# Attention moved behind the first wide block of the shared feed-forward, with the split down weights in a room of their own

## The chip, the cores and the metric

The kernel runs on one core of one Trainium2 chip. The metric is the device time in microseconds (us) of one execution. The kernel before has a median of 164.77 us over 3 runs (164.6 to 164.9).

## The reference, cut to what matters

```python
# x: (4, 512, 128) f32, normalised per token (layernorm) to xn; result: x + attention(xn) + ffn(xn)
y = einsum('btd,dr->btr', xn, U)                          # R = 32
dist_sq = n[:, :, None] + n[:, None, :] - 2.0 * cross     # n = sum(y*y), cross = y y^T, per batch
attention = einsum('btj,bjd->btd', softmax(-dist_sq), xn)

shared = silu(xn @ sg) * (xn @ su) @ sd                   # 128 -> 1024 -> 128
# routed: rms norm, router, top 2 of 8 experts, capacity 320 slots each, tokens gathered (xg)
eout = (silu(xg @ rg) * (xg @ ru)) @ rd                   # per expert 128 -> 512 -> 128
routed = scatter of eout * weight back to the tokens
```

## The kernel before, in words

All five engines run programs that are written out by hand: the order of the lines is the order of the work on an engine, and semaphores (`wait_ge`, `then_inc`) join the engines. TensorE works in f32; most products are split in three passes (hi by hi, hi by lo, lo by hi) of 512 columns, where "hi" is the operand rounded by a copy on ScalarE and "lo" is the rest, a subtraction on VectorE.

Tokens come in B = 4 batches of 512. The feed-forward is cut in chunks of 128 hidden columns, numbered q in `ORDER`. Chunks 0 to 7 are batch 0 of the shared feed-forward, 8 to 15 batch 1, 16 to 23 batch 2, then 32 chunks of the 8 experts (4 each), then 8 of batch 3. Batches 1 and 2 are called the wide blocks (`WIDE`); chunk 8 is `FIRST`. A chunk is worked as follows (`up_chunk`, L1200): TensorE makes the gate product (3 passes, `gate_done`), then the up product (3 passes, `chunk_done`); ScalarE makes silu of the gate (`silu_chunk`, L592); VectorE multiplies it with the up product in place in PSUM (`mult_chunk`, L925). In wide blocks and experts the hidden tile is then split, `split_hi` on ScalarE (L600) and `split_lo` on VectorE (L935), and the down projection of that chunk (`down_chunk`, L1279, 3 passes) follows on TensorE three chunks later (`LAG = 3`). Before the gate of a chunk TensorE waits for the silu of the chunk two earlier, whose PSUM bank it takes; before the up product from chunk 11 on it waits for the split of the chunk three earlier (`hid_split`).

Batch 0's down projection (`down_first_block`, L1254) is plain f32 from `hid_s` and `sd`, no split. The wide blocks use `sd_hi` and `sd_lo`, the split of `sd` (a copy of 128x1024 on ScalarE, L696, and a subtraction on VectorE, L1051, `sd_split`). In the kernel before these tiles, and the first split expert down weights `rd_hi`, `rd_lo`, lie in the room of `yL` and `yR`, the operands of the attention scores, so they can be written only as the attention is done with them.

The attention comes in the kernel before between batch 0's down projection and chunk 8. Per batch, TensorE makes four score tiles of 512 columns (`scores`, L1164), ScalarE their exponentials (`exps`, L582, tile `probs`), TensorE multiplies these with the tokens in two halves of 8 matmuls (`attend`, L1177; in f32, each has two rows in the trace), and VectorE divides by the sum and adds (`add_attention`, L914). The operands are prepared per batch by `project` (TensorE), `y_hi` (three ScalarE instructions), `norms` (TensorE), `n_hi`, `n_left` (ScalarE) and `n_lo` (two VectorE instructions). ScalarE needs another function table for the exponential than for silu; a change costs an ACT_TABLE_LOAD instruction on its queue.

GpSimd scatters token rows to `slots_dram` all through this time, SyncE issues the loads of expert weights as the splits of earlier ones are done.

Of the kernel before, what the change touches and what calls it, by code (L numbers as in the profile page):

```python
# [19 lines left out]
P = 128  # L20
# [6 lines left out]
def moe_attention_kernel(nc, x_in, U_in, rw_in, rg_in, ru_in, rd_in, sg_in, su_in, sd_in, out):  # L27
# [36 lines left out]
    FIRST = at["block", WIDE[0], 0]  # L64

# [44 lines left out]
    with ExitStack() as ctx:  # L110
# [93 lines left out]
        def down_weights_of(e):  # L204
            s = e % RD
            if s < 2:
# [7 lines left out]
        hid_s = sb("hid_s", [P, CS, S])  # L214
# [7 lines left out]
        assert CS * D + 2 * CR * D <= T  # L222
        sd_hi, sd_lo = [t[:, 0:CS * D].rearrange("p (c d) -> p c d", c=CS) for t in (yL, yR)]
        rd_hi, rd_lo = [t[:, CS * D:CS * D + 2 * CR * D].rearrange("p (s c d) -> p s c d", s=2, c=CR)
                        for t in (yL, yR)]
# [20 lines left out]
        down_b = [bank[4], bank[5]]  # L246
# [291 lines left out]
        def _(act):  # L538
# [84 lines left out]
            def round_down_weights(e):  # L623
                act.wait_ge(rd_loaded[e % 2], 16 * (e // 2 + 1))
                if e >= RD:
                    act.wait_ge(parts_used, nth_split[at["expert", e - RD, CR - 1]] + 1)
                elif e >= 2:
                    act.wait_ge(y_ready, B)
                    act.wait_ge(lg_done, 1)
                C.copy(down_weights_of(e)[0], rd_raw[:, e % 2, :, :]).then_inc(rd_hi_s, 1)  # L630
# [56 lines left out]
            exps(1)  # L687
            n_left(2)
            n_hi(3)
            n_left(3)  # L690
            exps(2)
            round_weights(0, 0)
            round_weights(0, 1)
            act.wait_ge(sd_loaded, 16)
            exps(3)
            C.copy(sd_hi, sd[:, :, :]).then_inc(sd_hi_s, 1)  # L696
            for q in range(FIRST, len(ORDER)):
                kind, i, c = ORDER[q]
                if job_after(q) is not None:
                    copy_out(job_after(q))  # L700
# [3 lines left out]
                if q - 1 in nth_split:  # L704
                    split_hi(q - 1)
                if kind == "block" and i == WIDE[0]:
                    if c == 0:
                        round_down_weights(0)
                    elif c in (1, 2):
                        round_weights(1, c - 1)  # L710
                    elif c == 3:
                        round_down_weights(1)
                    elif c in (4, 5):
                        round_weights(2, c - 4)
                    elif c == 6:
                        round_down_weights(2)
# [19 lines left out]
        def _(dve):  # L736
# [177 lines left out]
            def add_attention(b, h):  # L914

                dve.wait_ge(att_done, 2 * b + h + 1)
                o = down_b[h][:, 0:2 * (D + 1)].rearrange("p (r c) -> p r c", r=2)
# [39 lines left out]
            def block_sum(b):  # L957
                if b == 0:
                    dve.wait_ge(first_down, 1)
                    source = down_b[0]  # L960
# [82 lines left out]
            add_attention(0, 0)  # L1043
            n_lo(3)
            add_attention(0, 1)
            for b in range(1, B):
                add_attention(b, 0)
                add_attention(b, 1)
                if b == B - 2:
                    dve.wait_ge(sd_hi_s, 1)  # L1050
                    V.tensor_tensor(sd_lo, sd[:, :, :], sd_hi.bitcast(F32), ALU.subtract).then_inc(sd_split, 1)  # L1051
            for q in range(FIRST, len(ORDER)):
                kind, i, c = ORDER[q]
                if q == at["block", B - 1, 0]:
                    dve.wait_ge(block_added, 1)
                mult_chunk(q)
                if q - 1 in nth_split:
                    split_lo(q - 1)
# [8 lines left out]
                if kind == "block" and i == WIDE[0]:  # L1067
                    if c < 2:
                        split_weights(0, c)
                    elif c == 2:  # L1070
                        split_down_weights(0)
                    elif c in (3, 4):
                        split_weights(1, c - 3)
                    elif c == 5:
                        split_down_weights(1)
                    else:
                        split_weights(2, c - 6)
# [25 lines left out]
        def _(pe):  # L1103
# [60 lines left out]
            def scores(b):  # L1164
# [3 lines left out]
                for j in range(TG):  # L1168
                    if b == 0:
                        pe.wait_ge(hid_ready, CS)  # L1170
                    else:
                        pe.wait_ge(prob_ready, TG * (b - 1) + j + 1)
# [3 lines left out]
            def attend(b, h):  # L1176
# [3 lines left out]
                if b >= 1:  # L1180
                    pe.wait_ge(att_added, 2 * (b - 1) + h + 1)
                elif h == 0:
                    pe.wait_ge(block_added, 1)
                else:
                    pe.wait_ge(pos_ready, 1)
                for i in range(2 * h, 2 * h + 2):
                    for j in range(TG):
                        last = M(down_b[h][:, (D + 1) * (i % 2):(D + 1) * (i % 2 + 1)],  # L1188
# [11 lines left out]
            def up_chunk(q, w_hi, w_lo, m_hi, m_lo, between=None):  # L1200
                n, up = width(q), up_bank(q)
                before = q - 3 if q < 5 else q - 2
                if q >= 3:
                    pe.wait_ge(silu_ready, before + 1)
                parts(gate_bank(q)[:, 0:n], w_hi(0), w_lo(0), m_hi, m_lo).then_inc(gate_done, 1)
# [7 lines left out]
                elif q == FIRST + 2:  # L1213
                    pe.wait_ge(att_added, 2 * B - 1)
# [39 lines left out]
            def down_first_block(tiles):  # L1254
# [4 lines left out]
                for i in tiles:  # L1259
                    last = down_tile(down_b[0][:, D * i:D * i + D], i)  # L1260
# [18 lines left out]
            def down_chunk(q):  # L1279
# [11 lines left out]
                if job == 0 and c == 0:  # L1291
                    pe.wait_ge(att_added, 2 * B)
# [23 lines left out]
            def turn_slots(e):  # L1316
                pe.wait_ge(xg_loaded[e % XB], 32 * (e // XB + 1))
                if e == 0:
                    pe.wait_ge(y_ready, B)
# [98 lines left out]
```

## Time and profile before

| | |
|---|---|
| median of 3 runs | 164.77 us (164.6 to 164.9) |
| the profiled execution | 165.43 us |
| its span in the profile | 163.6 us |
| TensorE busy | 157.4 us, 96% |
| VectorE busy | 123.5 us, 75% |
| ScalarE busy | 103.2 us, 63% |
| GpSimd busy | 77.8 us, 48% |
| granted TensorE clock | 1.00 (2.4 GHz) in every slice |

The span is what the profiler saw between the first and the last instruction of the program; 1.83 us of the execution lie around it. A busy TensorE is one with a matmul in flight, and matmuls overlap: the distance between the starts of two is what a matmul costs, not its duration.

### The profile page before, as it was taken

How to read it: one execution, taken by the hardware profiler on the slowest of the kernel's cores; microseconds unless marked ns; L12 is line 12 of the kernel's file. 1: busy time of each engine (PE TensorE's matmuls, PEld its weight loads, DVE VectorE, ACT ScalarE, POOL GpSimd, SP SyncE). 2: the span in 40 equal slices, each digit the busy share in tenths (PEclk: the TensorE clock that was granted, in tenths of full speed). 3: DMA queues.
4: the chain of work that ended last, by engine and by line, in shares of the span. 5: the costliest groups of instructions: out<-in, count | busy, mean ns of one | idle time of the engine just before them, and what ended most of it. 6: DMA issues, size and time to landing. Idle time of an engine off the chain costs nothing.

```text
span 163.6 us, 3141 instructions
## 1 busy us (share of the span) xinstructions
PE 157.4 (96%) x983; PEld 137.6 (84%) x983; DVE 123.5 (75%) x302; ACT 103.2 (63%) x216; POOL 77.8 (48%) x87
## 2 busy tenths in 40 slices
PE   6989999999999999999999999999999999999991
PEld 6957765597779998888888899999999999888991
DVE  4898969997965278999998857867877777645862
ACT  3269686519979909876875566998786576444200
POOL 7060130047777777878200000589888875465000
PEclk9999999999999999999999999999999999999999
DMA  5999999961111110643567400054131311018476
GB/s 143 286 265 136 213 285 287 345 189 49 56 50 49 49 42 23 194 135 77 178 173 224 131 0 2 1 164 109 43 105 44 83 34 34 18 40 261 109 248 195
DMA packets 26335, 20.73 MB, mean 127 GB/s; under 512 B 2285, under 2 KB 22280, under 8 KB 26320
## 3 DMA queue, kind: packets, MB, share of 16 engines
q1 hardware_dynamic: 24528, 17.89, 40.9%
q0 software_dynamic: 1792, 2.65, 5.1%
q8 instruction: 8, 0.13, 0.3%
q14 instruction: 7, 0.06, 0.1%
HBM read 12.36 MB, written 7.92 MB: 124 GB/s over the span
## 4 chain that ended last, share of the span: by engine, by line
PE 90%; DVE 6%; ACT 1%; issue 1%
PE bank L1108 14%; PE bank L1110 14%; PE bank L1109 14%; PE bank L1250 9%; PE bank L1188 9%; PE bank L1298 5%; PE bank L1296 5%; PE bank L1297 5%; PE bank L1115 4%; PE bank L1173 2%; PE bank L1161 2%; PE bank L1312 2%; PE bank L1323 2%; DVE row L803 1%; DVE xnT_lo L810 1%; PE bank L1125 1%
## 5 line engine op out<-in xcount | busy, mean ns | idle before, releaser
L597 ACT ACTIVATE silu<-bank 128x512 f32<-128x512 f32 (+1 forms) x64 | 33.2, 520 | 32.2 <-PE bank L1110 31.9
L504 POOL DMA_INDIRECT slots_dram<-row,slot_i x32 | 34.7, 1085 | 22.3 <-issue 22.3
L932 DVE TENSOR_TENSOR bank<-bank,silu 128x320 f32<-128x320 f32 (+1 forms) x48 | 27.1, 565 | 15.3 <-ACT silu L597 12.6
L523 POOL DMA_INDIRECT routed_dram<-eo,xg x24 | 23.0, 959 | 11.6 <-DVE eo L972 6.3
L938 DVE TENSOR_TENSOR hid_lo<-bank,hid_hi 128x320 fp32r<-128x320 f32 (+1 forms) x48 | 26.3, 547 | 0.0
L1108 PE MATMUL bank<-xnT_hi,sw_hi 128*128 128x512 f32 x62 | 25.0, 404 | 0.1
L1110 PE MATMUL bank<-xnT_hi,sw_lo 128*128 128x512 f32 x62 | 24.3, 392 | 0.0
L1109 PE MATMUL bank<-xnT_lo,sw_hi 128*128 128x512 f32 x62 | 24.2, 390 | 0.0
L605 ACT CAST hid_hi<-bank 128x320 fp32r<-128x320 f32 (+1 forms) x48 | 22.9, 477 | 0.0
L511 POOL TENSOR_TENSOR ew_lo<-sw_raw,ew_hi 128x1024 fp32r<-128x1024 f32 x3 | 7.2, 2416 | 23.9 <-ACT ew_hi L621 23.9
L1188 PEld LDWEIGHTS bank<-row,probs 128*128 128x128 f32 x128 | 14.8, 191 | 1.1 <-ACT probs L589 0.9
L1108 PE MATMUL bank<-xgT_hi,ew_hi 128*128 128x320 f32 x48 | 15.7, 326 | 0.0
L1250 PEld LDWEIGHTS bank<-sd,hid_s 128*128 128x128 f32 x128 | 14.7, 192 | 1.0 <-issue 0.9
L1188 PE MATMUL bank<-row,probs 128*128 128x129 f32 x128 | 15.0, 275 | 0.0
L932 DVE TENSOR_TENSOR hid_s<-bank,silu 128x512 f32<-128x512 f32 x16 | 10.8, 687 | 5.5 <-PE bank L1110 5.1
L1250 PE MATMUL bank<-sd,hid_s 128*128 128x128 f32 x128 | 14.9, 276 | 0.0
L1109 PE MATMUL bank<-xgT_lo,ew_hi 128*128 128x320 f32 x48 | 14.8, 308 | 0.0
L1110 PE MATMUL bank<-xgT_hi,ew_lo 128*128 128x320 f32 x48 | 14.8, 308 | 0.0
L1108 PEld LDWEIGHTS bank<-xnT_hi,sw_hi 128*128 128x128 f32 x62 | 11.7, 188 | 3.5 <-issue 1.4
L1110 PEld LDWEIGHTS bank<-xnT_hi,sw_lo 128*128 128x128 f32 x62 | 11.6, 188 | 2.6
L1109 PEld LDWEIGHTS bank<-xnT_lo,sw_hi 128*128 128x128 f32 x62 | 11.7, 189 | 2.1
L1298 PE MATMUL bank<-hid_hi,yR 128*128 128x512 f32 (+1 forms) x32 | 11.3, 353 | 0.0
(181 smaller groups left out, 322.8 us busy)
## 6 DMA issues: line engine op xcount, KB each, us to landing
sw_raw<-in_L_ffn_rg_dram SPq DMA_DIRECT2D x8, 256.0 KB, 2.7
sw_raw<-in_L_ffn_ru_dram SPq DMA_DIRECT2D x8, 256.0 KB, 3.1
rd_raw<-in_L_ffn_rd_dram SPq DMA_DIRECT2D x8, 256.0 KB, 3.3
routed_dram<-fill SPq DMA_DIRECT2D x1, 2048.0 KB, 11.2
routed<-routed_dram SPq DMA_DIRECT2D x8, 256.0 KB, 4.4
slots_dram<-fill SPq DMA_DIRECT2D x1, 1300.0 KB, 12.1
xg<-slots_dram SPq DMA_DIRECT2D x8, 130.0 KB, 2.2
acc<-in_L_attn_x_dram SPq DMA_DIRECT2D x4, 256.0 KB, 4.0
```

The costliest lines, as they stand in the source:

```text
L504: G.indirect_dma_start(slots_dram, bass.IndirectOffsetOnAxis(slot_i[:, k, t:t + 1], 0), row[:, t, 0:RW], None, bounds_check=E * CAP - 1, o ...
L523: G.indirect_dma_start(routed_dram, bass.IndirectOffsetOnAxis(xg[0:n, e % XB, r, 1:2].bitcast(I32), 0), eo[0:n, e % 2, r, :], None, bounds ...
L597: C.activation(silu[:, q % 2, 0:n], gate_bank(q)[:, 0:n], ACT.Silu).then_inc(silu_ready, 1)
L605: C.copy(hid_hi[:, w % PARTS, 0:n], up_bank(q)[:, 0:n]).then_inc(hid_hi_s, 1)
L932: V.tensor_tensor(hid, up[:, 0:n], silu[:, q % 2, 0:n], ALU.mult).then_inc(hid_ready, 1)
L938: V.tensor_tensor(hid_lo[:, w % PARTS, 0:n], up_bank(q)[:, 0:n], hid_hi[:, w % PARTS, 0:n].bitcast(F32), ALU.subtract).then_inc(hid_split, 1)
L1108: M(o, w_hi, m_hi, start=True, stop=False)
L1109: M(o, w_hi, m_lo, start=False, stop=False)
L1110: return M(o, w_lo, m_hi, start=False, stop=True)
L1188: last = M(down_b[h][:, (D + 1) * (i % 2):(D + 1) * (i % 2 + 1)], probs[:, b % 2, j, P * i:P * i + P], xn_ones[:, TG * b + j, :], start=(j ...
L1250: last = M(o, hid_s[:, c, P * i:P * i + P], sd[:, c, :], start=(c == 0), stop=(c == CS - 1))
L1298: M(sums_b[:, 0:n], w_lo, hid_hi[:, w % PARTS, 0:n], start=False, stop=close).then_inc(parts_used, 1)
```

## The change

On TensorE, the block of `scores(1)` to `attend(3, 1)` is taken from before chunk 8 and put before chunk 16 (`SECOND`). `norms(3)` goes behind chunk 8. `scores(0)` stays where it was. On ScalarE and VectorE the exponentials 1 to 3, the additions of the attention and the split weights are put in other places accordingly: the rest of the norms' work (`n_left`, `n_hi`, `n_lo`), the split of `sd` and that of the expert weights now lie between the chunks of the first wide block. `sd_hi`, `sd_lo`, `rd_hi` and `rd_lo` have their own place, which is that of `hid_s`, free from batch 0's down projection (`first_down`) until the last block. The attention's halves go to banks 6 and 4 (`att_b`) where they went to 4 and 5. The core of the diff:

```diff
+        with ExitStack() as room:
+            hid_s = room.enter_context(nc.sbuf_tensor("hid_s", [P, CS, S], F32))
+        sd_hi, sd_lo = sb("sd_hi", [P, CS, D], F32R), sb("sd_lo", [P, CS, D], F32R)
+        rd_hi, rd_lo = sb("rd_hi", [P, 2, CR, D], F32R), sb("rd_lo", [P, 2, CR, D], F32R)
-        down_b = [bank[4], bank[5]]
+        down_b = bank[4]
+        att_b = [bank[6], bank[4]]
...
 # ScalarE
-            exps(1)
-            n_left(2)
-            n_hi(3)
-            n_left(3)
-            exps(2)
-            round_weights(0, 0)
-            round_weights(0, 1)
-            act.wait_ge(sd_loaded, 16)
-            exps(3)
-            C.copy(sd_hi, sd[:, :, :]).then_inc(sd_hi_s, 1)
             for q in range(FIRST, len(ORDER)):
                 kind, i, c = ORDER[q]
+                if q == SECOND:
+                    split_hi(q - 1)
+                    exps(1)
+                    round_weights(2, 0)
+                    exps(2)
+                    round_weights(2, 1)
+                    exps(3)
+                    round_down_weights(2)
...
                 if kind == "block" and i == WIDE[0]:
                     if c == 0:
+                        n_left(2)
+                        n_hi(3)
+                    elif c == 1:
+                        act.wait_ge(first_down, 1)
+                        C.copy(sd_hi[:, :, :], sd[:, :, :]).then_inc(sd_hi_s, 1)
+                    elif c == 2:
+                        n_left(3)
+                    elif c == 3:
+                        round_weights(0, 0)
...
 # VectorE
-            add_attention(0, 0)
-            n_lo(3)
-            add_attention(0, 1)
-            for b in range(1, B):
-                add_attention(b, 0)
-                add_attention(b, 1)
...
             for q in range(FIRST, len(ORDER)):
                 kind, i, c = ORDER[q]
+                if q == SECOND:
+                    split_lo(q - 1)
+                    split_down_weights(1)
+                    for b in range(B):
+                        add_attention(b, 0)
+                        if b in (1, 2):
+                            split_weights(2, b - 1)
+                        add_attention(b, 1)
                 mult_chunk(q)
...
                 if kind == "block" and i == WIDE[0]:
+                    if c == 1:
+                        n_lo(3)
                     elif c == 2:
+                        dve.wait_ge(sd_hi_s, 1)
+                        V.tensor_tensor(sd_lo[:, :, :], sd[:, :, :], sd_hi[:, :, :].bitcast(F32), ALU.subtract).then_inc(sd_split, 1)
...
 # TensorE
+                if q == FIRST:
+                    pe.wait_ge(prob_ready, TG)
...
                 elif q == FIRST + 2:
-                    pe.wait_ge(att_added, 2 * B - 1)
+                    pe.wait_ge(block_added, 1)
+                elif q == SECOND:
+                    pe.wait_ge(att_added, 2 * B)
...
-            for b in range(B):
-                if b + 1 < B:
-                    scores(b + 1)
-                attend(b, 0)
-                if b == 0:
-                    norms(3)
-                attend(b, 1)
             for q in range(FIRST, len(ORDER)):
                 kind, i, c = ORDER[q]
+                if q == SECOND:
+                    attend(0, 0)
+                    scores(1, range(3))
+                    attend(0, 1)
+                    scores(1, range(3, TG))
+                    for b in range(1, B):
+                        if b + 1 < B:
+                            scores(b + 1)
+                        attend(b, 0)
+                        attend(b, 1)
+                if q == FIRST + 1:
+                    norms(3)
```

ScalarE before, from the end of `y_hi(3)` (`yR` from PSUM) on: it goes straight to the exponentials of batch 1, and its table change and silu come much later.

```order
L567 CAST yR<-bank 96x512
L589 ACTIVATE probs<-bank 128x512 [waits score_done] x4
L579 ACTIVATE yL<-norm_parts,first_two,last_two 4x512 [waits norm_split]
L574 CAST norm_parts<-bank 4x512 [waits yL_ready,y_ready,n_done]
L579 ACTIVATE yL<-norm_parts,first_two,last_two 4x512 [waits norm_split]
```

ScalarE now, at the same place: L583 is `n_left`, L578 `n_hi`, L601 silu, L609 `split_hi`, L716 the rounded `sd`.

```order
L571 CAST yR<-bank 96x512
L601 ACT_TABLE_LOAD [waits hid_ready]
L601 ACTIVATE silu<-bank 128x512 [waits gate_done]
L583 ACTIVATE yL<-norm_parts,first_two,last_two 4x512 [waits norm_split]
L578 CAST norm_parts<-bank 4x512 [waits yL_ready,y_ready,n_done]
L601 ACTIVATE silu<-bank 128x512 [waits hid_ready,gate_done]
L609 CAST hid_hi<-bank 128x512 [waits hid_ready]
L716 CAST sd_hi<-sd 128x1024 [waits first_down]
L601 ACTIVATE silu<-bank 128x512 [waits hid_ready,gate_done]
```

The table load stands directly behind `y_hi(3)`, and between the silu of chunks 8, 9 and 10 stand two norm instructions, one split and the rounded `sd`.

VectorE before, around the subtraction that makes `sd_lo`: it lies between additions of the attention, seven instructions ahead of the first product of a wide chunk (L932).

```order
L1051 TENSOR_TENSOR yR<-sd,yL 128x1024 [waits sd_hi_s]
L919 RECIPROCAL rden<-bank 128x2 [waits att_done]
L921 SCALAR_TENSOR_TENSOR acc<-bank,rden,acc 128x128 [waits dve_step]
L921 SCALAR_TENSOR_TENSOR acc<-bank,rden,acc 128x128
...
L932 TENSOR_TENSOR bank<-bank,silu 128x512 [waits chunk_done,silu_ready]
```

VectorE now, from the products of chunks 8 and 9 (L943) on: L949 is `split_lo`, L918 and L922 are `n_lo(3)`, L1080 is `sd_lo`.

```order
L943 TENSOR_TENSOR bank<-bank,silu 128x512 [waits chunk_done,silu_ready] x2
L949 TENSOR_TENSOR hid_lo<-bank,hid_hi 128x512 [waits hid_hi_s]
L918 SCALAR_TENSOR_TENSOR norm_parts<-norm_parts,minus_lo,bank 4x512 [waits nhi_ready]
L922 TENSOR_SCALAR yR<-norm_parts,first_two,last_two 4x512 [waits norm_split]
L943 TENSOR_TENSOR bank<-bank,silu 128x512 [waits chunk_done,silu_ready]
L949 TENSOR_TENSOR hid_lo<-bank,hid_hi 128x512 [waits hid_hi_s]
L1080 TENSOR_TENSOR sd_lo<-sd,sd_hi 128x1024 [waits sd_hi_s]
```

`sd_lo` now comes behind the product and the split of chunks 10 and 9 in the first wide block.

TensorE now, from the gate of chunk 11 to the first down projection of a wide chunk: the three L1118 to L1120 rows are first the gate, then the up product.

```order
L1118 MATMUL bank<-xnT_hi,sw_hi 128x512 [waits silu_ready,xnT_ready]
L1119 MATMUL bank<-xnT_lo,sw_hi 128x512
L1120 MATMUL bank<-xnT_hi,sw_lo 128x512
L1118 MATMUL bank<-xnT_hi,sw_hi 128x512 [waits hid_split]
L1119 MATMUL bank<-xnT_lo,sw_hi 128x512
L1120 MATMUL bank<-xnT_hi,sw_lo 128x512
L1315 MATMUL bank<-hid_hi,sd_hi 128x512 [waits hid_split,slots_ready,sd_split]
```

The matmul that waits for `sd_split` stands behind chunk 11, in a queue in which nothing passes it.

## Rows read from the trace of the kernel before

**Rows 1.** The page, part 1: busy time, share of span, instructions.
```profile
PE 157.4 (96%) x983; PEld 137.6 (84%) x983; DVE 123.5 (75%) x302; ACT 103.2 (63%) x216; POOL 77.8 (48%) x87
```

**Rows 2.** Busy time by stretch: stretch, length, PE, PEld, DVE, ACT, POOL, clock, DMA.
```profile
18.00:160.00 142.00, 141.67 (x873) 124.55 (x871) 108.53 (x228) 93.72 (x196) 71.40 (x64) 1.00 0.39 114
...
153.00:160.00 7.00, 7.00 (x65) 6.97 (x63) 4.95 (x9) 0.00 (x0) 0.00 (x0) 1.00 0.64 189
```

**Rows 3.** Timeline of TensorE: start, duration, engine, line, tile, count.
```profile
41.65 0.40 PE L1110 MATMUL bank<-xnT_hi,U_lo 128*96 128x512 f32 x1
...
44.84 1.02 PE L1161 MATMUL bank<-ysq,half 32*4 32x512 f32 x2
...
60.18 0.48 PE L1108 MATMUL bank<-xnT_hi,sw_hi 128*128 128x512 f32 x1
...
60.96 0.40 PE L1108 MATMUL bank<-xnT_hi,sw_hi 128*128 128x512 f32 x1
...
65.73 0.39 PE L1296 MATMUL bank<-hid_hi,yL 128*128 128x512 f32 x1
...
67.80 0.39 PE L1296 MATMUL bank<-hid_hi,yL 128*128 128x512 f32 x1
```

**Rows 4.** Timeline of ScalarE.
```profile
28.72 0.60 ACT L597 ACTIVATE silu<-bank 128x512 f32<-128x512 f32 x1 [0.79 <-PE bank L1110]
29.34 1.28 ACT L679 ACT_TABLE_LOAD   x1
30.64 0.21 ACT L679 ACTIVATE e<-m 128x16 f32<-128x16 f32 x1
...
39.00 2.03 ACT L589 ACTIVATE probs<-bank 128x512 f32<-128x512 f32 x4
41.05 0.81 ACT L579 ACTIVATE yL<-norm_parts,first_two,last_two 4x512 fp32r<-4x512 f32 x1
41.97 0.58 ACT L574 CAST norm_parts<-bank 4x512 fp32r<-4x512 f32 x1
42.58 0.59 ACT L565 ACTIVATE ysq<-bank 32x512 f32<-32x512 f32 x1
...
43.53 0.57 ACT L567 CAST yR<-bank 96x512 fp32r<-96x512 f32 x1
...
54.59 1.07 ACT L696 CAST yL<-sd 128x1024 fp32r<-128x1024 f32 x1
...
62.53 0.60 ACT L597 ACTIVATE silu<-bank 128x512 f32<-128x512 f32 x1 [0.27 <-PE bank L1110]
63.02 0.58 ACT L605 CAST hid_hi<-bank 128x512 fp32r<-128x512 f32 x1
```

**Rows 5.** Timeline of VectorE.
```profile
47.59 0.76 DVE L907 SCALAR_TENSOR_TENSOR norm_parts<-norm_parts,minus_lo,bank 4x512 fp32r<-4x512 f32 x1 [1.15 <-ACT norm_parts L574]
48.38 0.55 DVE L911 TENSOR_SCALAR yR<-norm_parts,first_two,last_two 4x512 fp32r<-4x512 f32 x1
...
57.62 1.22 DVE L1051 TENSOR_TENSOR yR<-sd,yL 128x1024 fp32r<-128x1024 f32 x1
...
60.67 0.61 DVE L921 SCALAR_TENSOR_TENSOR acc<-bank,rden,acc 128x128 f32<-128x128 f32 x2
...
63.28 0.70 DVE L932 TENSOR_TENSOR bank<-bank,silu 128x512 f32<-128x512 f32 x1
63.89 0.68 DVE L938 TENSOR_TENSOR hid_lo<-bank,hid_hi 128x512 fp32r<-128x512 f32 x1
```

**Rows 6.** Timeline of all engines near 138 us: a silu, and who waited.
```profile
137.81 0.44 ACT L597 ACTIVATE silu<-bank 128x320 f32<-128x320 f32 x1 [0.57 <-PE bank L1110]
...
138.32 0.50 DVE L932 TENSOR_TENSOR bank<-bank,silu 128x320 f32<-128x320 f32 x1 [0.43 <-ACT silu L597]
```

**Rows 7.** The chain that ended last: start, length, work.
```profile
53.27 7.15 PE bank L1188 x64
...
153.02 7.16 PE bank L1250 x64
```

More of the change, by code:

```diff
@@ L64, in moe_attention_kernel @@
     FIRST = at["block", WIDE[0], 0]
+    SECOND = at["block", WIDE[1], 0]
     SPLIT = [q for q, (kind, i, _) in enumerate(ORDER) if kind == "expert" or i in WIDE]
@@ L218, in moe_attention_kernel @@
         assert CS == 2 * TG and B % 2 == 0
[L222 to L225, printed above, removed]
         turned_out = sb("turned_out", [P, S])
@@ L703, in _ @@
                     copy_out(len(JOBS) - 1)
-                if q - 1 in nth_split:
+                if q - 1 in nth_split and q != SECOND:
                     split_hi(q - 1)
@@ L707, in _ @@
                     if c == 0:
+                        n_left(2)
+                        n_hi(3)
+                    elif c == 1:
+                        act.wait_ge(first_down, 1)
+                        C.copy(sd_hi[:, :, :], sd[:, :, :]).then_inc(sd_hi_s, 1)
[3 more added lines that the diff above has]
+                        round_weights(0, 0)
+                    elif c == 4:
+                        round_weights(0, 1)
                         round_down_weights(0)
-                    elif c in (1, 2):
-                        round_weights(1, c - 1)
-                    elif c == 3:
+                    elif c in (5, 6):
+                        round_weights(1, c - 5)
+                    else:
                         round_down_weights(1)
[L713 to L716, printed above, removed]
                 elif kind == "block" and i == EARLY - 1:
@@ L1042, in _ @@
             y_lo(3)
-            add_attention(0, 0)
-            n_lo(3)
-            add_attention(0, 1)
-            for b in range(1, B):
-                add_attention(b, 0)
-                add_attention(b, 1)
-                if b == B - 2:
-                    dve.wait_ge(sd_hi_s, 1)
-                    V.tensor_tensor(sd_lo, sd[:, :, :], sd_hi.bitcast(F32), ALU.subtract).then_inc(sd_split, 1)
             for q in range(FIRST, len(ORDER)):
                 kind, i, c = ORDER[q]
-                if q == at["block", B - 1, 0]:
-                    dve.wait_ge(block_added, 1)
+                if q == SECOND:
[6 more added lines that the diff above has]
+                        add_attention(b, 1)
                 mult_chunk(q)
-                if q - 1 in nth_split:
+                if q - 1 in nth_split and q != SECOND:
                     split_lo(q - 1)
@@ L1162, in norms, with scores @@
                   ).then_inc(n_done, 1)
-            def scores(b):
+            def scores(b, js=range(TG)):
                 pe.wait_ge(y_ready, b + 1)
                 pe.wait_ge(yL_ready, b + 1)
-                for j in range(TG):
+                for j in js:
                     if b == 0:
                         pe.wait_ge(hid_ready, CS)
+                    elif b > 1:
+                        pe.wait_ge(prob_ready, TG * (b - 1) + j + 1)
+                    elif j < 2:
+                        pe.wait_ge(hid_ready, SECOND)
+                        pe.wait_ge(hid_split, nth_split[SECOND - 2] + 1)
                     else:
-                        pe.wait_ge(prob_ready, TG * (b - 1) + j + 1)
+                        pe.wait_ge(hid_split, nth_split[SECOND - 1] + 1)
                     M(bank[j][:, :], yL[0:3 * R + 4, S * b + P * j:S * b + P * j + P],
@@ L1259, in down_first_block @@
                 for i in tiles:
-                    last = down_tile(down_b[0][:, D * i:D * i + D], i)
+                    last = down_tile(down_b[:, D * i:D * i + D], i)
                 if TG - 1 in tiles:
```

31 lines of the change are left out of this document (15 added, 16 removed).

## The prediction

> **What bounds the kernel now.** I read the busy times first: TensorE is busy 157.4 of 163.6 us [rows 1], so everything else matters only where it makes TensorE wait. The second view is the busy time by stretch: from 18 to 160 us TensorE is busy 141.67 of 142.00 us at full granted clock [rows 2]. What it loses there in idle time is 0.33 us, and that is all which a better order could give back in this stretch. A busy TensorE can still be a slow one, so I looked at the distance of the matmuls. In the wide block the six passes of a chunk and the three of a down projection repeat every 67.80 - 65.73 = 2.07 us [rows 3], 0.23 us a pass of 512 columns. In the attention 64 rows take 7.15 us, 0.112 us each, and the plain f32 down projection at the end takes 7.16 us for 64 [rows 7], in a stretch where ScalarE and GpSimd do nothing at all [rows 2]. So the attention runs at the pace of the same kind of matmul that nobody disturbs. TensorE is the bound, and it has no stall here that a move could remove.
>
> **What the change does to TensorE's own work.** It moves instructions and adds none. The attention after chunk 15 costs what it cost before chunk 8, and the norms behind chunk 8 likewise. The sum for TensorE's work is 0. What is left is whether the instructions it waits for now come in time, and here the order has changed for the worse. I follow the first wide block in its new place, by the starts of this trace. Up to the end of project(3) nothing is moved, so the clock times of before hold until there.
>
> TensorE, undisturbed: the last pass of project(3) starts at 41.65 [rows 3], the gate of chunk 8 at 41.9 or so. Six passes of 0.228 end at 43.3, norms(3) takes until 44.2 (busy 1.02, some 0.95 to the next start [rows 3]), chunk 9 until 45.6, chunk 10 until 47.0, chunk 11 until 48.3. At 48.3 the first down projection of a wide chunk would start.
>
> ScalarE: n_left(1), n_hi(2) and the three instructions of y_hi(3) are at the same place as before; the last starts at 43.53 and ends at 44.10 [rows 4]. Before, exponentials followed, with the table already there. Now a table load follows: 1.28 us, and the next instruction starts 1.30 after its start [rows 4]. So the silu of chunk 8 starts at 45.4 and ends at 46.0 (duration 0.60 [rows 4]). n_left(2) follows 0.49 after its start, n_hi(3) 0.92 after that (41.05 to 41.97), the silu of chunk 9 another 0.6 (41.97 to 42.58) [rows 4]: 47.4 to 48.0. Then split_hi(8) at 47.9, the rounded sd at 48.4 (1.07 [rows 4]), the silu of chunk 10 at 49.45, ending 50.05, split_hi(9) at 49.95.
>
> VectorE starts a product 0.07 after its silu (137.81 + 0.44 to 138.32 [rows 6]). Product 8 at 46.1, product 9 at 48.1; the distance to what follows is 0.61 (63.28 to 63.89 [rows 5]): split_lo(8) at 48.7, done at 49.35. Then n_lo(3), two instructions, 0.79 and 0.57 (47.59 to 48.38, and 0.55 long [rows 5]): until 50.65. Product 10 until 51.25, split_lo(9) until 51.85, and only then sd_lo, 1.22 [rows 5]: done at 53.07.
>
> TensorE against this: the gate of chunk 10 needs silu 8: 46.07 where it could start at 45.6, a loss of 0.45. The gate of chunk 11 needs silu 9: 48.05 where 47.45 was possible, 0.6 more. The up product of chunk 11 takes the bank of product 8 and needs split_lo(8): 49.45 for 48.75, 0.7 more; it is through at 50.15. The first down projection needs sd_split: 53.15, 3.0 more. Sum of the four: 53.15 - 48.3 = **4.85 us**. Behind the last wait all of chunk 12 is queued, and everything after it.
>
> From there the engines keep up: a chunk is 2.07 us on TensorE, ScalarE has at most four instructions of 0.5, VectorE three of 0.61 and once four, and the wait has given both a lead of some 2 us. Chunk 12 starts at 53.85, and the attention at 62.1 where it would have been 57.2.
>
> In the attention's new place, by its start A: VectorE's last product ends near A + 0.6, split_hi(15) at A + 1.2, then the second added table load to A + 2.5, three exponentials of 0.51 (2.03 for four [rows 4]) to A + 4.05. The fourth score tile is made at A + 4.35 and its exponential ends at A + 5.3; score tile 3 of batch 2 could start at A + 5.3. Likewise score tile 2 of batch 1 needs split_lo(15), which ends near A + 2.4, and could start at A + 2.3. I charge **0.2 us** for both, between 0 and 0.6. Batches 2 and 3 have a lead: 2.03 of exponentials and a cast in some 4.5 us. The third table load falls in the last 3 us of the attention, when ScalarE has nothing to do, so it costs nothing; if that cover were gone, 1.3.
>
> After the attention the up product of chunk 16 takes bank 4, in which attend(3, 1) left its result, and waits for the last addition. In the trace chunk 8 starts its gate at 60.18 and its up product at 60.96, and the addition runs from 60.67 to 61.28 [rows 3, 5]: with 0.07 to 0.1 for the semaphore 61.36, a loss of **0.4 us**. Before, that up product went to bank 1 and the wait was two chunks later.
>
> The rest costs nothing. sd_hi needs first_down, which stands on TensorE's queue ahead of project(3) and so is done by 41.65 [rows 3]. The weights of experts 0 and 1 are still split in the first wide block, which now comes earlier, so SyncE, which waits for them, issues the next loads no later; those of expert 2 are split in the attention, on engines that wait there, and are needed only behind batch 2. GpSimd's scatter is not touched, and TensorE asks for its slots 5 us later. The last 3.4 us, behind the last matmul, move as a whole.
>
> Sum: 4.85 + 0.2 + 0.4 = 5.45 us. This execution had a span of 163.6 and 165.43 us in all, 0.66 above the median of 164.77. Against the median that gives **170.2 us**. The bounds of the four waits come from the same rows: with 0.47 in place of 0.6 behind n_hi and no semaphore time they sum to 4.3, with 0.1 at each of ten hand-overs in the two chains and VectorE slowed by ScalarE's traffic to its longest rows, to 5.8. With the other two terms the likeliest case has 169.1 to 171.5.
>
> **A rule against the change, of the table load.** The trace has 1.30 us from the start of a load to the start of the next instruction, and the silu ahead of it had ended 0.02 before, at 28.72 + 0.60 [rows 4]. The Trainium skill, "ScalarE: Activation LUTs", section "What ACT_TABLE_LOAD costs", counts a drain of 1.38 us on top of a load of 1.28, so 2.66 for each change of function set. By that both table loads which are on the path would be 1.36 longer, and the sum as an estimate 8 us. The trace shows no such drain, and I go by the trace.
>
> **The rivals.**
> First, the clock. TensorE would stand idle for 3.0 us, with three shorter gaps ahead. In the 142 us up to 160 it is idle for 0.33 us in all, at a granted clock of 1.00 [rows 2], so no row shows what happens. If the clock fell to the lower level of 1.2 GHz, passes of 0.23 us would take 0.46, and each us at that level would cost half of itself. Between none of the block and the 8.3 us of work in chunks 12 to 15 at the lower level the loss is 0 to 8.3; I take two chunks of work, 4.1 us more: 174.3. The Trainium skill, "TensorE: Matmul & The Clock Gate", section "HAM oscillation — how this bites in real kernels", says that waits between bursts of matmuls let the clock fall and have it paid again each time; by that rule this case would be the likelier. Chance 0.12.
>
> Second, shorter waits: if ScalarE or VectorE can take the sd split ahead of what I think holds it, the wait for sd_split shrinks to what sd_hi itself allows: 48.4 + 1.07 + 1.22 = 50.7, and TensorE loses 2.4 in the four waits. That gives 164.77 + 2.4 + 0.6 = 167.8. Both engines work in the order written, and the order has product 10 and split_lo(9) ahead of sd_lo, so this asks for something that the profile speaks against. Chance 0.08.
>
> Third, the other side: the attention is slow where it is and would run faster between the wide blocks. Its 128 rows take 14.3 us at 0.112. If work on other engines or on the memory held them back, they would gain in the new place; to break even they would have to come down by 5.45 / 128 = 0.043 to 0.07 us each. For it: ScalarE and GpSimd are both busy around it. Against it: 64 rows of the same size at the same 0.112 with those engines idle [rows 2, 7]. At 0.06 the time would be 163.5. Chance 0.04.
>
> Fourth, the move does what it says and nothing waits: ScalarE's lead is such that the two norm instructions and the sd split are off TensorE's path. Then the time stays at 164.8. It would need ScalarE free by 4 us earlier, and its queue up to 44.1 is that of before. Chance 0.03.
>
> **How the numbers follow.** The likeliest case has 0.73, with 170.2. The rivals have 0.12, 0.08, 0.04 and 0.03. The range from 168.5 to 172.5 holds the likeliest case nearly whole and the smaller half of the clock's; it leaves out a long fall of the clock, the shorter waits and the other side, together about 0.2. Slower by over 0.2% (0.33 us, about what a measurement of this kernel can tell from no change): 0.93, the likeliest, the clock and the shorter waits. Within 0.2%: 0.03, the fourth. Faster: 0.04, the third.
>
> **What would show it.** In the profile of the changed kernel TensorE has idle time between 46 and 54 us, the longest stretch, near 3 us, in front of the first down projection of a wide chunk (bank<-hid_hi,sd_hi), and VectorE's sd_lo ends just before it near 53. ScalarE has an ACT_TABLE_LOAD near 44 and no idle time from there to about 52. The up product of chunk 16 has a gap of 0.4 behind the attention. The attention's rows still stand 0.112 apart. If TensorE has no gap there, or sd_lo ends by 49, the prediction is wrong; if the gap is there and the granted clock behind it is below 1.00, the first rival holds.

## The result and the profile after

The changed kernel takes 172.41 us (median of 10 runs, 172.19 to 173.94) against 164.83 us for the kernel before (10 runs, 164.6 to 165.44). The ratio is 1.0473 with a 95% interval of 1.0442 to 1.0504. The ratio goes by the means, 172.74 and 164.93 us. The forecast was 170.2 us, and the direction and the place of the loss were right, but the time lies at the upper end of the range that was given, 172.5: the median just inside it, the time by the ratio beyond it (1.0473 x 164.83 = 172.63). The profiled execution took 173.93 us, with a span of 172.1 for 163.6 before. Of the twelve executions of the changed kernel eight took 172.2 to 173.0 us at a mean granted clock of 0.987 to 0.990 and four, the profiled one among them, 173.5 to 173.9 us at 0.978 to 0.980.

The order of reading is that of the prediction. First the page of the changed kernel, busy times and the granted clock in 40 slices of the span:

```profile
PE 161.7 (94%) x983; PEld 138.9 (81%) x983; DVE 123.8 (72%) x302; ACT 106.2 (62%) x218; POOL 75.4 (44%) x87
...
PEclk9999999999995699999999999999999999999999
```

Against [rows 1] the instructions are the same in number, and TensorE is busy for 161.7 us where it was busy for 157.4. Idle time explains a longer span, but not more busy time: in two slices the clock is not that of before, and the slow passes below make up 2.4 of these 4.3 us. Then TensorE's waits in the changed kernel, in total, times and longest (us); of before there was none between 20 and 152 us:

```profile
PE bank L1315 <- DVE sd_lo L1080: 3.0, 1, 3.0
...
PE bank L1118 <- ACT silu L601: 0.7, 2, 0.5
PE bank L1118 <- DVE hid_lo L949: 0.4, 1, 0.4
...
PE bank L1118 <- DVE acc L932: 0.2, 1, 0.2
```

These are the four waits that the prediction named in the first wide block, and the one in front of chunk 16. Their times, from the timeline of TensorE in the changed kernel:

```profile
41.66 0.40 PE L1120 MATMUL bank<-xnT_hi,U_lo 128*96 128x512 f32 x1
...
46.16 0.47 PE L1118 MATMUL bank<-xnT_hi,sw_hi 128*128 128x512 f32 x1 [0.21 <-ACT silu L601]
...
48.30 0.47 PE L1118 MATMUL bank<-xnT_hi,sw_hi 128*128 128x512 f32 x1 [0.52 <-ACT silu L601]
...
49.67 0.50 PE L1118 MATMUL bank<-xnT_hi,sw_hi 128*128 128x512 f32 x1 [0.43 <-DVE hid_lo L949]
...
53.63 0.79 PE L1315 MATMUL bank<-hid_hi,sd_hi 128*128 128x512 f32 x1 [2.99 <-DVE sd_lo L1080]
...
55.07 0.63 PE L1118 MATMUL bank<-xnT_hi,sw_hi 128*128 128x512 f32 x1
55.50 0.63 PE L1119 MATMUL bank<-xnT_lo,sw_hi 128*128 128x512 f32 x1
...
58.81 0.39 PE L1118 MATMUL bank<-xnT_hi,sw_hi 128*128 128x512 f32 x1
59.04 0.39 PE L1119 MATMUL bank<-xnT_lo,sw_hi 128*128 128x512 f32 x1
...
75.50 7.31 PE L1203 MATMUL bank<-row,probs 128*128 128x129 f32 x64
82.57 0.48 PE L1118 MATMUL bank<-xnT_hi,sw_hi 128*128 128x512 f32 x1
```

In the kernel before chunk 16 starts here:

```profile
74.67 0.39 PE L1108 MATMUL bank<-xnT_hi,sw_hi 128*128 128x512 f32 x1
```

Project(3) ends as in [rows 3]. The reader is to see two things. The first down projection starts at 53.63, for 53.15 in the forecast and 48.3 without waits: the waits cost 5.3 us. Behind it the passes stand 0.43 us apart (55.07, 55.50) until 58.81, and from there 0.23 as before. The 12 passes from 53.63 to 58.81 (a down projection, chunk 12, a down projection) take 5.18 us, and at the old distance they take 2.76, by 0.69 + 2.07. That is another 2.4 us, and the stretches of the changed kernel show why (stretch, length, PE, PEld, DVE, ACT, POOL, granted clock, DMA):

```profile
50.00:52.00 2.00, 0.64 (x3) 0.19 (x1) 1.90 (x4) 1.95 (x4) 1.53 (x2) 0.96 0.10 33
52.00:54.00 2.00, 0.37 (x1) 0.38 (x2) 2.00 (x3) 1.23 (x3) 1.55 (x2) 0.50 0.20 67
54.00:56.00 2.00, 2.00 (x6) 1.52 (x6) 0.77 (x2) 0.00 (x0) 1.40 (x2) 0.50 0.10 33
```

The clock fell to the lower level, 1.2 GHz, while TensorE stood idle, and stayed there until 58.6. In the stretch from 52 to 54 VectorE is busy all the time: it makes sd_lo there. Chunk 16 starts at 82.57 for 74.67 before, 7.90 later, of which 5.3 are waits, 2.4 the clock, and the rest, 0.2, lies in the attention. The 2.4 us belong to an execution with the longer fall; the four runs with it take some 1.5 us more than the other eight. Of the 8.5 us of the span another 0.35 is the wait of chunk 16's up product, and the last 0.25 comes later.

### The profile page after: what moved, and what is told of

The parts are those of the page before. It is cut to its first block, busy times and chain, and to the rows that moved or that the text cites. A ratio compares the mean times of both kernels' runs of the same rounds, so it can differ in the third digit from the quotient of the medians.

```text
span 172.1 us, 3147 instructions
## 1 busy us (share of the span) xinstructions
PE 161.7 (94%) x983; PEld 138.9 (81%) x983; DVE 123.8 (72%) x302; ACT 106.2 (62%) x218; POOL 75.4 (44%) x87
## 4 chain that ended last, share of the span: by engine, by line
PE 65%; DVE 14%; DMA 9%; ACT 6%; issue 4%; POOLq 1%; SPq 1%; DVEq 0%; POOL 0%; ACTq 0%
PE bank L1118 10%; PE bank L1120 9%; PE bank L1119 9%; PE bank L1203 7%; PE bank L1315 5%; DMA routed_dram<-eo,xg 4%; PE bank L1316 4%; PE bank L1317 4%; PE bank L1125 4%; PE bank L1269 3%; DMA routed<-routed_dram 3%; DVE hid_lo L949 2%; DVE bank L943 2%; PE bank L1188 2%; DMA xg<-slots_dram 1%
## 5 line engine op out<-in xcount | busy, mean ns | idle before, releaser
L601 ACT ACTIVATE silu<-bank 128x512 f32<-128x512 f32 (+1 forms) x64 | 33.1, 520 | 36.7 <-PE bank L1120 36.5
L943 DVE TENSOR_TENSOR bank<-bank,silu 128x320 f32<-128x320 f32 (+1 forms) x48 | 27.2, 566 | 22.3 <-ACT silu L601 14.8
L508 POOL DMA_INDIRECT slots_dram<-row,slot_i x32 | 32.3, 1009 | 22.3 <-issue 22.3
L1118 PE MATMUL bank<-xnT_hi,sw_hi 128*128 128x512 f32 x62 | 26.0, 420 | 1.5 <-ACT silu L601 0.7
L949 DVE TENSOR_TENSOR hid_lo<-bank,hid_hi 128x320 fp32r<-128x320 f32 (+1 forms) x48 | 26.3, 548 | 0.1
L1120 PE MATMUL bank<-xnT_hi,sw_lo 128*128 128x512 f32 x62 | 24.8, 401 | 0.0
L1119 PE MATMUL bank<-xnT_lo,sw_hi 128*128 128x512 f32 x62 | 24.7, 398 | 0.0
L609 ACT CAST hid_hi<-bank 128x320 fp32r<-128x320 f32 (+1 forms) x48 | 22.9, 476 | 0.2 <-DVE bank L943 0.2
L1118 PEld LDWEIGHTS bank<-xnT_hi,sw_hi 128*128 128x128 f32 x62 | 12.0, 194 | 7.4 <-issue 3.8
L1118 PE MATMUL bank<-xgT_hi,ew_hi 128*128 128x320 f32 x48 | 15.7, 326 | 0.0
L1120 PE MATMUL bank<-xgT_hi,ew_lo 128*128 128x320 f32 x48 | 14.8, 308 | 0.0
L943 DVE TENSOR_TENSOR hid_s<-bank,silu 128x512 f32<-128x512 f32 x16 | 10.8, 687 | 5.5 <-PE bank L1120 5.1
L1120 PEld LDWEIGHTS bank<-xnT_hi,sw_lo 128*128 128x128 f32 x62 | 11.9, 192 | 2.7
L593 ACT ACTIVATE probs<-bank 128x512 f32<-128x512 f32 x16 | 8.3, 597 | 2.3 <-PE bank L1188 2.3
```

Source lines behind the costliest of these rows:

```text
L508: G.indirect_dma_start(slots_dram, bass.IndirectOffsetOnAxis(slot_i[:, k, t:t + 1], 0), row[:, t, 0:RW], None, bounds_check=E * CAP - 1, o ...
L601: C.activation(silu[:, q % 2, 0:n], gate_bank(q)[:, 0:n], ACT.Silu).then_inc(silu_ready, 1)
L609: C.copy(hid_hi[:, w % PARTS, 0:n], up_bank(q)[:, 0:n]).then_inc(hid_hi_s, 1)
L943: V.tensor_tensor(hid, up[:, 0:n], silu[:, q % 2, 0:n], ALU.mult).then_inc(hid_ready, 1)
L949: V.tensor_tensor(hid_lo[:, w % PARTS, 0:n], up_bank(q)[:, 0:n], hid_hi[:, w % PARTS, 0:n].bitcast(F32), ALU.subtract).then_inc(hid_split, 1)
L1118: M(o, w_hi, m_hi, start=True, stop=False)
```

## The experiments

The theory after the result: one chain through ScalarE's and VectorE's queues makes sd_lo late, TensorE waits for it, and the idle time lets the clock fall. The first rival is that the slow passes have a cause of their own. The second is that another wait would hold the first wide block anyway. The kernels fill and norms_late start from the changed kernel, sd_first from norms_late, sd_first_bank7 from sd_first and dve_light from sd_first_bank7; the three idle ones start from the kernel before.

**fill: the clock alone.**

```diff
+                if q == FIRST + 3:
+                    pe.wait_ge(y_ready, 3)
+                    for _ in range(28):
+                        M(bank[6][:, 0:P], ones_bf[:, :], ones_bf[:, :], start=True, stop=True)
                 for p in chunks_down(q):
                     down_chunk(p)
```

> The changed kernel with 28 bf16 matmuls of 128 columns of ones into an unused bank ahead of the first down projection of a wide chunk, where TensorE stood idle for 2.99 us; every wait stays. Theory (the wait for sd_lo and, on top of it, a fall of TensorE's clock to 1.2 GHz that the idle time brings): the wait stays near 53.6 us on TensorE, but the clock keeps 1.00 behind it, chunk 12 to 13 stand 0.23 us a pass, and the time falls by 1.3 to 2.4 us to 170.0 to 171.1. Rival (the slow passes have another cause, such as the split operands in their new place): passes of 0.43 us behind the wait as before, 172.4 us.

Measured: 170.92 us (170.73 to 171.17), ratio to before 1.0361 (1.0331 to 1.0390), mean granted clock 0.999 to 1.00 in its four runs, where the twelve runs of the changed kernel have 0.978 to 0.990. TensorE in this kernel:

```profile
50.39 1.74 PE L1407 MATMUL bank<-ones_bf 128*128 128x128 bf16 x28
53.53 0.50 PE L1315 MATMUL bank<-hid_hi,sd_hi 128*128 128x512 f32 x1 [1.40 <-DVE sd_lo L1080]
53.87 0.39 PE L1316 MATMUL bank<-hid_lo,sd_hi 128*128 128x512 f32 x1
54.10 0.40 PE L1317 MATMUL bank<-hid_hi,sd_lo 128*128 128x512 f32 x1
```

The down projection waits for sd_lo until the same time (53.53), and nothing useful was added, yet the kernel is 1.5 us faster. The passes behind the wait stand 0.23 apart. So the slow passes were the clock, and the clock fell because TensorE had nothing to do. What is left, 170.92, is what the prediction priced at 170.2 without the clock.

**norms_late: four instructions out of the chain.**

```diff
 # ScalarE
                     if c == 0:
-                        n_left(2)
-                        n_hi(3)
...
                     elif c == 3:
+                        n_left(2)
+                        n_hi(3)
                         round_weights(0, 0)
 # VectorE
-                    if c == 1:
-                        n_lo(3)
...
+                    elif c == 3:
+                        n_lo(3)
```

> The changed kernel with n_left(2), n_hi(3) and n_lo(3) moved behind chunk 11 and n_left(3) behind chunk 12, so that they no longer stand ahead of sd_hi and sd_lo. Theory (one chain through ScalarE's and VectorE's queues holds sd_lo): sd_lo ends 2.1 us earlier, at 51.4 us instead of 53.58, TensorE's idle time in front of the first down projection is 2.4 us and its waits sum to 3.0 for 5.2; the time is 168.2 to 170.3, the lower end if the clock then stays at 1.00. Rival (the table load alone holds the block): the waits fall by less than 0.5 us, 172 us.

Measured: 170.56 us (169.25 to 170.67), ratio 1.0310 (1.0259 to 1.0360).

```profile
51.45 0.50 PE L1313 MATMUL bank<-hid_hi,sd_hi 128*128 128x512 f32 x1 [2.28 <-DVE sd_lo L1076]
...
52.25 0.40 PE L1116 MATMUL bank<-xnT_hi,sw_hi 128*128 128x512 f32 x1
52.48 0.57 PE L1117 MATMUL bank<-xnT_lo,sw_hi 128*128 128x512 f32 x1
52.85 0.63 PE L1118 MATMUL bank<-xnT_hi,sw_lo 128*128 128x512 f32 x1
```

The wait ends at 51.45 where 51.4 was expected, so the chain is as described, and the rival on record, the table load alone, falls. The gain in time is 1.85 of the 2.2 us by which the wait ends earlier; the median lies 0.3 above the upper end of what was expected. In the profile the clock still fell, after an idle time of 2.28 us, and it fell 1 us after TensorE had begun to work again. Of the four runs two have a mean clock of 0.989 and 0.990 (170.56 and 170.67 us) and two of 1.00. These two took 169.25 and 170.57 us, so the clock is not all that sets this kernel's runs apart; the rest was not traced.

**sd_first: sd_lo ahead of product 10.**

```diff
-                    if c == 2:
+                    if c == 1:
                         dve.wait_ge(sd_hi_s, 1)
                         V.tensor_tensor(sd_lo[:, :, :], sd[:, :, :], sd_hi[:, :, :].bitcast(F32), ALU.subtract).then_inc(sd_split, 1)
```

> As the kernel before it, and sd_lo also stands one chunk earlier on VectorE, ahead of product 10 and split_lo(9). Theory: sd_lo ends near 49.6 us, TensorE is idle for 0.6 us in front of the first down projection, its waits in the first wide block sum to 1.2 (0.45 of them from the table load), the clock stays at 1.00 in the whole span, and the time is 166.6 to 167.2. Rival (the attention between the wide blocks costs by itself, or the clock falls at any gap): 168.5 or more.

Measured: 169.34 us (169.16 to 169.68), ratio 1.0257 (1.0229 to 1.0285), clock 1.00. The wait for sd_lo ends at 49.65 and costs 0.58, as expected, but the time is 2 us too long for the theory and lies where the rival had put it. The rival named two causes. The clock is not one, since idle times of 0.58 and 0.83 us left it at 1.00. TensorE's waits in this kernel show where the time went:

```profile
PE bank L1186 <- DVE hid_lo L947: 1.2, 2, 0.8
PE bank L1313 <- DVE sd_lo L1076: 0.6, 1, 0.6
...
PE bank L1116 <- DVE hid_lo L947: 0.3, 1, 0.3
```

The longest wait is a new one: the scores of batch 1 (L1186), at 62.25 and 63.36, for the last splits of the first wide block, whose banks they take. The prediction had said that the engines keep up from chunk 12 on, since the wait for sd_lo gives them a lead of 2 us. Here the wait was gone, and so was the lead. VectorE in this kernel, near the end of the block:

```profile
56.62 0.70 DVE L941 TENSOR_TENSOR bank<-bank,silu 128x512 f32<-128x512 f32 x1 [0.81 <-ACT silu L601]
...
60.22 0.68 DVE L953 TENSOR_TENSOR ew_lo<-sw_raw,ew_hi 128x512 fp32r<-128x512 f32 x1
...
61.43 0.68 DVE L947 TENSOR_TENSOR hid_lo<-bank,hid_hi 128x512 fp32r<-128x512 f32 x1
62.02 0.68 DVE L953 TENSOR_TENSOR ew_lo<-sw_raw,ew_hi 128x512 fp32r<-128x512 f32 x1
62.62 0.68 DVE L947 TENSOR_TENSOR hid_lo<-bank,hid_hi 128x512 fp32r<-128x512 f32 x1
```

From 56.62 on it works without a gap, and subtractions of expert weights that nobody waits for stand between the splits that the scores wait for. New theory: VectorE has more to do in the first wide block than TensorE gives it time for. But just ahead, at 56.62, VectorE itself had waited 0.81 us for a silu, so ScalarE has a part in its lateness.

**sd_first_bank7: the bank of the attention's second half.**

```diff
-        att_b = [bank[6], bank[4]]
+        att_b = [bank[6], bank[7]]
...
-                elif q == SECOND:
-                    pe.wait_ge(att_added, 2 * B)
...
                 if job == 0:
-                    pe.wait_ge(y_ready, B)
+                    pe.wait_ge(att_added, 2 * B)
```

> As the kernel before it, and the attention's second half goes to bank 7 in place of bank 4, so that the up product of chunk 16 does not wait for the last addition. Theory: the gap of 0.35 us in front of that product goes, and the time falls by 0.3 to 0.4 us against the kernel before it: 166.2 to 166.8. Rival (the engines are late there anyway, as the split of chunk 13): no difference within 0.1 us.

Measured: 168.74 us (168.59 to 169.20), ratio 1.0232 (1.0201 to 1.0264), 0.6 below sd_first; the lowest runs of the two are 168.59 and 169.16. The time expected, 166.2 to 166.8, was counted from the theory of sd_first and fell with it; the step is what this run tests. The wait in front of chunk 16's up product is no longer in the list of TensorE's waits, so the step of 0.4 in the prediction was a real one. The profiles show no cause for the other 0.2, and the runs of the two kernels overlap at 169.2.

**dve_light: three subtractions out of the block.**

```diff
 # VectorE, at SECOND
-                    split_down_weights(1)
                     for b in range(B):
                         add_attention(b, 0)
+                        if b == 0:
+                            split_down_weights(0)
+                            split_weights(1, 0)
                         if b in (1, 2):
                             split_weights(2, b - 1)
                         add_attention(b, 1)
+                        if b == 0:
+                            split_weights(1, 1)
+                            split_down_weights(1)
 # VectorE, in the first wide block
-                    elif c == 6:
-                        split_down_weights(0)
-                        split_weights(1, 0)
-                    elif c == 7:
-                        split_weights(1, 1)
```

> As sd_first_bank7, and three subtractions on VectorE (the two of expert 1's weights and the one of expert 0's down weights) are moved from the first wide block into the attention behind it, where VectorE waits. Theory (the wait that sd_first took away came back because VectorE has more work in the first wide block than TensorE, so the last splits come late): the waits of the scores on hid_lo, 0.84 and 0.41 us, and that of chunk 15, 0.29, go, and the time falls from 168.74 by 1.2 to 1.7 us to 167.0 to 167.6. Rival (ScalarE, which makes the rounded half first, is what comes late there): the waits stay within 0.3 us and so does the time, 168.4 to 168.8.

Measured: 167.31 us (167.21 to 168.55), ratio 1.0127 (1.0094 to 1.0160). TensorE's waits in this kernel, in total, times and longest (us):

```profile
PE bank L1116 <- ACT silu L601: 0.7, 2, 0.5
PE bank L1311 <- DVE sd_lo L1081: 0.6, 1, 0.6
...
PE bank L1116 <- DVE hid_lo L947: 0.3, 1, 0.3
```

The waits of the scores are gone and the time is as expected, so VectorE's subtractions were what held the scores. One part was wrong: the wait of chunk 15 (0.3) stayed, and there it is ScalarE that comes late. Its queue, VectorE's and TensorE's in this kernel:

```profile
55.54 0.81 ACT L583 ACTIVATE yL<-norm_parts,first_two,last_two 4x512 fp32r<-4x512 f32 x1
...
57.01 0.70 DVE L941 TENSOR_TENSOR bank<-bank,silu 128x512 f32<-128x512 f32 x1 [0.81 <-ACT silu L601]
...
58.35 0.50 PE L1116 MATMUL bank<-xnT_hi,sw_hi 128*128 128x512 f32 x1 [0.30 <-DVE hid_lo L947]
```

The first row is n_left(3), which norms_late had put behind chunk 12. The silu of chunk 13 stands behind it on ScalarE (56.38); VectorE stands idle for 0.81 us until that silu is there, makes the product and then the split that chunk 15's up product waits for. Moving VectorE's work could not remove this. Of the 0.7 us for silu in the list, 0.21 is the table load's, in front of chunk 10 (at 46.44), and 0.45 is a wait at 14.90 in batch 0's part, which the change doesn't touch.

**idle_long, idle_short, idle_longer: idle time in the kernel before.** Nothing is moved; the first down projection of a wide chunk waits for a load that nobody needs. The edit of idle_long (in idle_short the 3 is a 2; in idle_longer SyncE waits for this load and issues a second one, and TensorE waits for both):

```diff
+            sp.wait_ge(hid_ready, FIRST + 3)
+            sp.dma_start(U_raw[:, :], U_in).then_inc(late, 16)
             for e in range(2, 5):
                 next_expert_weights(e)
...
+                if q == FIRST + 3:
+                    pe.wait_ge(late, 16)
                 for p in chunks_down(q):
                     down_chunk(p)
```

> The kernel before, with one wait added: TensorE's first down projection of a wide chunk waits for a 16 KB load of U_raw (again the same data) that SyncE issues when product 10 is done. Nothing else is moved. Theory (idle time alone lowers the clock): TensorE is idle near 66 us for 2.5 to 3 us, the granted clock falls to 0.50 behind it, and the time is 164.8 + 2.7 + 1.3 to 2.4, so 168.8 to 170. Rival (the clock fell in the changed kernel because of the thin block of 8 us ahead of the wait, not because of one idle time of 3 us): the clock stays at 1.00 and the time is 167.3 to 167.8.

> The same wait, but SyncE issues the load when product 9 is done, 1.8 us earlier. Theory: TensorE is idle for some 0.7 to 1.2 us, the clock stays at 1.00, and the time is 165.5 to 166.0. Rival (any gap of TensorE lowers the clock): 167 or more.

> The kernel before, with the added wait of idle_long made longer by a second load of U_raw that SyncE issues when the first has landed. Theory (idle time alone lowers the clock, and 2 us were too short for it in most runs): TensorE is idle for 4 to 4.7 us, the granted clock falls to 0.50 in every run, and the time is 165.0 + 4.4 + 1.3 to 2.4, so 170.5 to 172. Rival (the sparse stretch ahead of the wait in the changed kernel is needed): the clock stays at 1.00 and the time is 169.1 to 169.8.

Measured: idle_short 165.00 us, ratio 0.9992 (0.9972 to 1.0012), with no wait of TensorE at all; the load was there in time, so this run tells nothing about a short gap. idle_long 167.46 us (166.82 to 168.99), ratio 1.0155 (1.0083 to 1.0227): in the profile an idle time of 1.97 us and a clock of 1.00; of its four runs one has a mean clock of 0.990, and that one is the slowest, 168.99. Time and clock are those of the rival, but the idle time was shorter than the 2.5 to 3 us that both asked for, so the run does not decide between them. idle_longer 170.88 us (170.47 to 171.42), ratio 1.0340 (1.0295 to 1.0385), with a mean clock of 0.980 to 0.990 in all four runs. TensorE in the profile of idle_longer:

```profile
69.39 0.50 PE L1301 MATMUL bank<-hid_hi,yL 128*128 128x512 f32 x1 [3.42 <-DMA U_raw<-in_L_attn_U_dram]
...
70.42 0.54 PE L1114 MATMUL bank<-xnT_lo,sw_hi 128*128 128x512 f32 x1
70.76 0.63 PE L1115 MATMUL bank<-xnT_hi,sw_lo 128*128 128x512 f32 x1
...
73.74 0.49 PE L1113 MATMUL bank<-xnT_hi,sw_hi 128*128 128x512 f32 x1
```

An idle time of 3.42 us in the kernel before, with a dense stretch of matmuls ahead of it, brings the same fall to 0.43 us a pass. The sparse 8 us ahead of the wait in the changed kernel are not needed for it; whether they make the fall longer there is not shown. The idle time was expected at 4 to 4.7 us and was shorter, so that the time lies in the range named is partly luck.

No version was faster than the kernel before. Taking the worst waits out of the changed kernel brought it from 172.4 to 167.3, 2.3 us above the kernel before.

## Why the prediction was wrong in size

Against the forecast of 170.2 us the median is 2.2 too long. By the medians 1.5 of it is the clock (172.41 against 170.92 of fill) and 0.7 the rest, most of it in the four waits.

**TensorE's own work, 0.** Right. In the changed kernel the attention and the wide block take their old distances where nothing waits and the clock is full (0.23 from 58.81 to 59.04; 64 rows of the attention in 7.07 us from 75.50 to 82.57, 0.110 each, for 0.112 in [rows 7]), and no row shows a gain.

**The four waits, 4.85.** Right in place and order, 0.45 short in size: sd_lo ended at 53.58 for 53.07. (The four parts as the prediction lists them add up to 4.75; 4.85 is the difference of its times.) Every link of the chain can be checked in VectorE's timeline of the changed kernel:

```profile
46.05 0.70 DVE L943 TENSOR_TENSOR bank<-bank,silu 128x512 f32<-128x512 f32 x1 [0.43 <-ACT silu L601]
48.19 0.70 DVE L943 TENSOR_TENSOR bank<-bank,silu 128x512 f32<-128x512 f32 x1 [1.44 <-ACT silu L601]
48.92 0.69 DVE L949 TENSOR_TENSOR hid_lo<-bank,hid_hi 128x512 fp32r<-128x512 f32 x1
49.65 0.76 DVE L918 SCALAR_TENSOR_TENSOR norm_parts<-norm_parts,minus_lo,bank 4x512 fp32r<-4x512 f32 x1
50.44 0.55 DVE L922 TENSOR_SCALAR yR<-norm_parts,first_two,last_two 4x512 fp32r<-4x512 f32 x1
51.02 0.70 DVE L943 TENSOR_TENSOR bank<-bank,silu 128x512 f32<-128x512 f32 x1
51.75 0.69 DVE L949 TENSOR_TENSOR hid_lo<-bank,hid_hi 128x512 fp32r<-128x512 f32 x1
52.36 1.22 DVE L1080 TENSOR_TENSOR sd_lo<-sd,sd_hi 128x1024 fp32r<-128x1024 f32 x1
```

Product 9 came 0.1 late, and then three distances are 0.73 where the prediction took 0.61 from a denser stretch [rows 5]: an instruction and the next did not overlap in these places. The table load was 1.28 and its successor came 1.30 behind its start, as in [rows 4]:

```profile
43.53 0.57 ACT L571 CAST yR<-bank 96x512 fp32r<-96x512 f32 x1
44.12 1.28 ACT L601 ACT_TABLE_LOAD   x1
45.42 0.60 ACT L601 ACTIVATE silu<-bank 128x512 f32<-128x512 f32 x1
```

The load starts 0.02 behind the end of the instruction ahead of it. The drain that the Trainium skill, "ScalarE: Activation LUTs", section "What ACT_TABLE_LOAD costs", adds to a table load is not in this trace either.

**The clock, 0 in the likeliest case.** This is the step that failed. The prediction had the fall of the clock as its first rival, with a chance of 0.12 and a price of 4.1 us, since no row of the kernel before showed one. The clock fell in all twelve runs, and its price was 2.4 us in the profile, which has the longer fall, and 1.5 us between the medians of the changed kernel and of fill. A missing row was taken for a sign against the fall, where TensorE had simply never been idle for so long: 0.33 us in all in the 142 us of [rows 2]. The Trainium skill, "TensorE: Matmul & The Clock Gate", section "HAM oscillation — how this bites in real kernels", was set against the trace there and given the smaller weight. What it says of waits between bursts of matmuls came true here, at a single wait of 2.99 us.

**"From there the engines keep up."** True for the changed kernel, but for a reason that made it a loss: the 3 us of waiting were the lead. sd_first took the wait away and VectorE's load showed behind it, 1.2 us in front of the scores, and ScalarE's with 0.3 in front of chunk 15. The prediction counted the instructions of both by chunk and did not sum them over the block.

**The attention, 0.2, and chunk 16, 0.4.** About right: chunk 16 starts 0.2 later than waits and clock explain, and its up product at 83.72 for 83.35 undisturbed. The first two table loads were on the path or near it, the third was covered, as said.

**The rest, 0.** The scatter and the loads stayed off the path in the first 100 us. The 0.25 us that the span gained behind chunk 16 was not followed up.

**The rivals.** The first came true in kind: the clock fell in the longest wait, on top of the 170.9 us without it. Its price was too high, 4.1 us for 1.5 between the medians, so the measured 172.4 lies about midway between the likeliest case and this rival's 174.3, in the smaller half of the clock's case, which the range was to hold and met only at its edge. The shorter waits, the faster attention and no wait at all are out by the rows above.

## What to carry to other kernels

Where the busiest engine has almost no idle time (0.33 us in 142 here) and its instructions keep their pace, a reordering has almost nothing to win, and what it loses is found by following the new order through the queues of the other engines up to the first wait; that chain came out within 0.5 us. Price a new wait of TensorE with what the clock can take behind it, also when no trace at hand has shown the clock fall; here it fell in runs with waits of 2 to 3.4 us. Sum each helper engine's work over the whole block it is moved into, since a wait that is taken away can uncover that sum, as in sd_first.

## What the runs showed of the hardware

The clock does not always fall within the idle stretch. In the profile of the changed kernel it fell during the 2.99 us idle time. In those of norms_late (2.28 us idle) and idle_longer (3.42 us) TensorE had worked again for 1.0 us before its passes went from 0.23 to 0.43 us, the lower of the two levels of 1.2 and 2.4 GHz. With shorter idle times it came out differently from run to run: of norms_late two of four runs show a fall, of idle_long (1.97 us idle in the profile) one of four. In the profiles the clock stayed down for 3.3 us of work in norms_late and idle_longer and for 5 us in the changed kernel. With 28 small matmuls on ones, 1.74 us in all, in the changed kernel's gap it stayed at 1.00.
